# Issuing the second filling of loads without waiting for an earlier store

### What does this kernel compute?

```python
x = normal((8, 512, 128, 128), float32)      # batch, channels, height, width
wc = normal((4, 128, 128), float32) * 0.02

def _L0_conv_ref(x, wc):
    B, C, H, W = x.shape
    xr = jnp.transpose(x, (0, 2, 3, 1)).reshape(B, H, W, 4, 128)
    out = jnp.einsum('bhwij,ijk->bhwik', xr, wc)
    out = out.reshape(B, H, W, C).transpose(0, 3, 1, 2)
    return jax.nn.gelu(x + out, approximate=False)
```

### What was edited?

The wait of ACT for store 6 (`tile_stored[EMPTIED - 2]`) ahead of the second filling is taken out. Each load of the second filling still waits for the store that empties its slot: stores 0, 1, 2 and 3. The order of ACT's instructions, SyncE's program and all transfers stay as they are.

```diff
             for t in range(TILES):
                 if t == SLOTS:
-                    act.wait_ge(tile_stored[EMPTIED - 2], DMA)
                     for u in range(SLOTS, TILES):
                         act.wait_ge(tile_stored[u - SLOTS], DMA)
                         act.dma_start(slots[:, u % SLOTS, :], x[u]).then_inc(tile_loaded[u], DMA)
```

### What did one profiled run look like?

One profiled execution on the slowest core, in us unless ns is written; L12 is line 12 of the kernel. 1 busy time (PEld: TensorE's weight loads), 2 busy tenths in 40 slices (PEclk: granted clock), 3 DMA queues, 4 the chain that ended last, 5 costly groups with the idle time before them and its releaser, 6 DMA issues.

```text
span 202.9 us, 968 instructions; the slowest of 8 cores (201.4 to 202.9 us)
## 1 busy us (share of the span) xinstructions
PE 136.1 (67%) x256; PEld 57.2 (28%) x256; DVE 78.4 (39%) x64; ACT 68.8 (34%) x65; POOL 0.2 (0%) x4
## 2 busy tenths in 40 slices
PE   0069999999999999999999200019999997000000
PEld 0024444444444444444444000004444442000000
DVE  0006665656556465565656300002655656000000
ACT  0006645455454544545455400001455454200000
POOL 0000000000000000000000000000000000000000
PEclk9999988888888888888888755556888888555555
DMA  5999999999999999999999994999999999999993
GB/s 185 312 317 313 362 339 326 339 339 346 352 371 317 338 357 417 400 355 349 358 355 352 355 333 145 271 291 287 339 329 426 339 358 358 362 339 346 362 349 161
DMA packets 4756, 67.23 MB, mean 331 GB/s; under 512 B 528, under 2 KB 656, under 8 KB 656
## 3 DMA queue, kind: packets, MB, share of 16 engines
q1 hardware_dynamic: 4032, 58.72, 82.3%
q10 hardware_dynamic: 720, 8.45, 13.6%
HBM read 33.62 MB, written 33.55 MB: 331 GB/s over the span
## 4 chain that ended last, share of the span: by engine, by line
PE 67%; DMA 11%; another core or an unknown queue 4%; DVE 1%; ACT 1%; issue 0%; ACTq 0%; DVEq 0%
PE products L93 67%; DMA slots<-x 6%; DMA weights<-wc 5%; DVE slots L105 1%; ACT slots L120 1%; DVEq L104 0%; ACTq L119 0%; ACTq L115 0%; ACTq L113 0%
## 5 line engine op out<-in xcount | busy, mean ns | idle before, releaser
L93 PE MATMUL products<-slots,weights 128*128 128x512 f32 x256 | 136.1, 704 | 35.2 <-DMA slots<-x 23.4
L105 DVE TENSOR_TENSOR slots<-products,slots 128x1024 f32<-128x1024 f32 x64 | 78.4, 1225 | 94.2 <-PE products L93 94.2
L120 ACT ACTIVATE slots<-slots 128x1024 f32<-128x1024 f32 x64 | 67.5, 1057 | 87.9 <-DVE slots L105 87.9
L93 PEld LDWEIGHTS products<-slots,weights 128*128 128x128 f32 x256 | 57.2, 225 | 113.0 <-issue 113.0
L120 ACT ACT_TABLE_LOAD x1 | 1.3, 1283 | 17.0 <-DVE slots L105 17.0
L35 POOL MEMSET const-bfloat16-1.0<- 128x1 bf16 x1 | 0.1, 102 | 0.0
L35 POOL MEMSET const-uint8-127<- 128x1 uint8 x1 | 0.1, 101 | 0.0
L35 POOL MEMSET const-float32-0.0<- 128x1 f32 x1 | 0.1, 99 | 0.5 <-issue 0.5
L35 POOL MEMSET const-float32-1.0<- 128x1 f32 x1 | 0.1, 98 | 0.0
## 6 DMA issues: line engine op xcount, KB each, us to landing
out<-slots SPq DMA_DIRECT2D x16, 2048.0 KB, 41.2
slots<-x SPq DMA_DIRECT2D x12, 2048.0 KB, 43.5
slots<-x ACTq DMA_DIRECT2D x4, 2048.0 KB, 21.6
weights<-wc ACTq DMA_DIRECT2D x1, 64.0 KB, 10.5
```

The lines of the kernel that those rows point to most:

```text
L93: last = nc.tensor.matmul(products[:, n % PSUM_SLOTS, bank:bank + BANK], weights[:, :], cells(t, k * CHUNK + bank, BANK), start=True, stop ...
L105: nc.vector.tensor_tensor(cells(t, k * CHUNK, CHUNK), products[:, n % PSUM_SLOTS, :], cells(t, k * CHUNK, CHUNK), ADD).then_inc(sum_ready, 1)
L120: nc.scalar.activation(cells(t, k * CHUNK, CHUNK), cells(t, k * CHUNK, CHUNK), GELU).then_inc(gelu_ready, 1)
```

### What were the times without the change?

| what | value |
|---|---|
| median of 3 runs | 205.67 us (205.62 to 206.02) |
| profiled execution, its own time | 204.69 us |
| its span on the slowest core | 202.9 us |
| PE busy | 136.1 us (67%) |
| DVE busy | 78.4 us (39%) |
| ACT busy | 68.8 us (34%) |
| HBM read, written | 33.62 MB, 33.55 MB |
| mean rate over the span | 331 GB/s |

### What happened to the run time?

New time over old: 1.0034, so close to no change.

The kernel after takes 206.37 us (median of 21 runs), the kernel before 205.78 us (21 runs): a ratio of 1.0034, 95% interval 1.0022 to 1.0045. The forecast was 201.9 us. The change makes the kernel slightly slower.

A forecast was written before the change was run, and what follows sets the result against it. The prediction took the moving of bytes, not an engine, to bound the kernel around the change. From 205.7 us it took 2.9 for the closed hole and 0.9 for faster overlap, giving 201.9 us, between 200.3 and 203.5.

The forecast's parts named there:

- the hole of 2.9 us: Turn from stores to loads, 121 to 127 us: idle DMA that issuing the four loads early closes, taking 2.9 us off.
- Where load 15 overlaps stores the rate is 383.: Second term, at the same turn: loads beside the 2.5 MB of stores left move at 383 GB/s; 0.9 of 3.0 us counted.
- The price of reads beside it, 279 GB/s: Rate of reads alone in 130 to 135 us, set against 351 GB/s for stores alone in the second term.
- The rival, that loads arriving among stores are slow for as long as they run: Second filling: all 8.4 MB of loads at 279 GB/s take 30 us against 24, about 206.5 us; slower given 0.04.

### Why was the prediction wrong?

**The main cause.** The change was to close a hole in the DMA traffic where the first 8 stores end and the last four loads begin. It did, and the bytes did not move faster. In 115 to 130 us the eight cores had a mean DMA share of 0.93 and moved 301 GB/s each before; after, a share of 1.01 and 299 GB/s. When loads are issued beside running stores, the rate falls for some 7 us with all DMA engines busy: to 203 to 256 GB/s on core 1, to a mean of 245 over the cores in 115 to 120. The packets of the stores slow down first: in 117 to 122 core 1 moved 1.05 MB of stores and not one packet of loads, where before it moved 1.67 MB of stores. Against 351 GB/s, the rate of stores alone, the turn costs (351 - 301) x 15 = 0.75 MB or 2.1 us with the hole, and 0.79 MB or 2.2 us without it. The filled hole gave nothing, because the fall of the rate took as much as the hole had. With both in one queue, the missing bytes in that stretch are 2.4 us and the kernel took 206.78 us; with the loads issued a tile earlier the dip moved to 107 to 115 us, the missing bytes were 2.1 us, and it took 206.82 us. So the price of the turn was much the same with one queue or two, and at either moment.

**The step that the hole of 2.9 us closes and that this shift passes through load 14 to the last store.** It failed. It was to take 2.9 us off, and the kernel became 0.6 us slower (206.37 against 205.78). The idle DMA share was turned into time at the full rate, as if the rate of the rest would stay; it fell. And the 2.9 us were one core's, which had the widest hole of the eight; their mean was 1.1 us. Even on that core the stores did not end before store 6 was seen: between 124 and 130 us another 11 packets of its stores begin, so the hole is DMA engines that run out of stores one after another. The path itself was judged rightly: transfers, not PE, set the end, and they pass through load 14. The first store behind it went out at 149.3 us before and 150.3 after, as means of the cores: 1.0 us later, not 2.9 earlier. An idle share of DMA can cost time. With ACT waiting for store 7 instead of store 6 it grew to a mean of 5.0 us and the kernel was 2.1 us slower than before (208.02 against 205.89). But the 1.1 us that were there cost nothing that this change could win.

**"Where load 15 overlaps stores the rate is 383."** From this the prediction took 0.9 us more. The reading was right and its use wrong. It is the rate at the turn from loads to stores. At the opposite turn loads and stores together do run fast in the end (a mean of 360 GB/s in 125 to 130, and 385 in 115 to 120 with the loads issued a tile earlier), but only behind the fall to a mean of 245, which the prediction put at nothing. Over 115 to 130 us nothing is left of the 0.9. The price of reads beside it, 279 GB/s, was that of the lowest 5 us; over 130 to 150 us the eight cores had a mean of 314.

**The rival, that loads arriving among stores are slow for as long as they run.** It was given as about 206.5 us. It named the right place, but with a fall that lasts for all the loads; the measured one lasts about 7 us and replaces the hole instead of adding to it. The time does not follow from its own terms either: 6 us more and 2.9 us back give 205.7 + 6 - 2.9 = 208.8. That 206.5 lies beside the measured 206.37 is luck.

**Why the turn costs anything.** It takes other cores at work. One core alone ran close to 430 GB/s (410 to 446 in windows of 5 us) through loads, stores and both turns, and took 163.12 us without the change and 162.99 us with it; among eight, stores ran at 351 and loads mostly at 290 to 350 (means of the cores over 5 us). The Trainium skill, "HBM Reference", section "Specifications (TRN2)", says that two cores share a memory domain, that each gets about 358 GB/s when both stream, and that one alone measures about 425, bounded by its DMA engines. The 351 and 430 of these traces agree. But where stores follow loads (80 to 85 us) all eight cores moved a mean of 412 for 5 us, so the share is no bound on a short stretch. That the shared thing is the memory is the likely reading; that it is pairs that share it, and why stores slow down when loads are waiting, was not tried here.

**What stays open.** Equal bytes at 130 us would explain no change, and the kernel is 0.34% slower. In the two profiles a core then moves a mean of 300 GB/s in 130 to 150 us after (up to about 140 still with the last of the stores), against 314 before. The landing of load 14, read from the issue of store 8, spreads over 3.1 us on the eight cores instead of 1.3 and is 1.0 us later as a mean. That is where the two traces part. Some of it may be chance, as the profiled executions differ by more (2.5 us) than the medians do (0.6). No run isolates why the rate is lower there.

### What carries over to other kernels?

When all cores stream, read the rate (GB/s) of every core around a hole, not only the DMA share of the slowest one: a hole is worth filling only by the bytes that the filled stretch will move, and at a turn from stores to loads that was no more than with the hole. Fewer turns, not closer ones, might save here; that was not tried. Take the rate of an overlap from a turn of the same direction, and count the stretch before the overlap begins.

### What did the runs show of the hardware that was not expected?

- The two turns are opposites. Where the stores follow the first loads (75 to 85 us) the eight cores move a mean of 399 GB/s each in the kernel before, and 412 in its second half; where loads follow stores in the kernel after they move 245 in 115 to 120. In that dip it is the packets of the stores that get longer, before a load's packet begins (core 1: 1.08 us instead of 0.66 as a mean, small packets included). Why loads that only wait slow the stores down, no run here tests.
- As a mean over the span one core alone moved 416 GB/s (about 430 in its steady stretches), and a core among eight 327 to 331; with 67 MB per core this is the difference between 161.5 us of span and 202.9 (before) or 205.4 (after).
- A DMA share of 1.00 to 1.03 went with anything from 210 GB/s (core 1 after, 117.5 to 120 us) to 439 (one core alone). The share says that packets are under way, not how fast.
